# Four shared products moved into the feed-forward's last hidden step, and six experts' weight splits moved to GpSimd

### What is the reference?

```python
x = x + attention(layernorm(x)); x = x + cross_attention(layernorm(x), ctx, mask)
x = x + ffn(layernorm(x))                         # 4096 tokens of 512

def ffn(fx):
    shared_out = swiglu(fx @ w_shared_in) @ w_shared_out
    probs = softmax(fx @ w_gate + gate_bias); top_val, top_idx = top_k(probs, 2)
    hid = swiglu(fx @ w1_shared)                  # one hidden vector for all experts
    routed_out = sum over e of wdense[:, e] * (hid @ w2[e])      # 8 experts, 512 x 512
    return shared_out + routed_out
```

### Which lines change?

`hidden_layers` and `experts` now share buffers (`Bridge`): four source rows, four residual rows, two pairs of parts, four PSUM banks, and semaphores. In the last hidden step the sync queue loads eight `hT` tiles and four x2 tiles; ScalarE and VectorE split six of the tiles; TensorE makes products 0 to 3 after its last pair. `experts` begins its products at 4. ScalarE and VectorE split the weights of experts 0 and 1, GpSimd loads and splits those of experts 2 to 7, and a routed product of the first 47 waits for its own expert's weights alone.

```diff
+class Bridge:
+    ROWS, ACCS, BANKS, MADE, SPLIT = 4, 5, 4, 4, 6
...
+                    def load_first():            # sync queue, last step, ahead of the hT stores
+                        sp.wait_ge(o_low, steps + 2)
+                        sp.wait_ge(turned, R * steps)
...
+                        for g in range(2 * Bridge.ROWS):
+                            if g >= Bridge.ROWS:
+                                sp.wait_ge(bridge.low, g + 1)
+                            sp.dma_start(bridge.rows[:, g % R, :], one(hT, g).rearrange("p c n -> p (c n)")).then_inc(
+                                bridge.src_in[g % Bridge.ROWS], 16)
+                            if g < Bridge.ROWS:
+                                sp.dma_start(bridge.part[:, g, :], one(tokens(x2), g)).then_inc(bridge.part_in[g], 16)
...
+                        if not more:                 # TensorE, after the last pair
+                            for g in range(Bridge.MADE):
+                                first_product(g)
+                    def first_product(g):
+                        pe.wait_ge(bridge.low, g + 1 + Bridge.ROWS)
+                        for c in range(DC):
+                            last = matmul3(pe, bridge.banks[g][:, :], [part_of(g, n)[:, c * P:(c + 1) * P] for n in range(2)],
+                                           [w[:, c, :] for w in ws], c == 0, c == DC - 1)
+                        last.then_inc(bridge.multiplied, 1)
...
+                    def high_first(g):               # ScalarE; VectorE has low_first(g)
+                        act.wait_ge(bridge.src_in[g % Bridge.ROWS], 16 * (g // Bridge.ROWS + 1))
+                        act.activation(part_of(g, 0), bridge.rows[:, g % Bridge.ROWS, :], ACT.Copy).then_inc(bridge.high, 1)
...
+    LOADED_AT, SPLIT_AT = {MADE + 2: 0, MADE + 4: 1}, {MADE + 7: 0, MADE + 10: 1}
...
-                for t in range(FIRST):
-                    load_shared(t, t)
+                for t in range(MADE, FIRST):
                     load_part(t)
-                    if t % 2 and t // 2 < E:
-                        load_weight(t // 2)
+                    if LOADED - MADE + t < FIRST:
+                        load_shared(LOADED - MADE + t, LOADED - MADE + t)
+                    if t in LOADED_AT:
+                        load_weight(LOADED_AT[t])
...
+                def draw_weight(e):                  # GpSimd
+                    if e >= STAGES:
+                        pool.wait_ge(w_low, e - STAGES + 1)
+                    pool.dma_start(w_in[e % STAGES][:, :, :],
+                                   w2[e].rearrange("(c p) n -> p c n", p=P)).then_inc(w_drawn[e % STAGES], 16)
+                def split_weight(e):
+                    pool.wait_ge(w_drawn[e % STAGES], 16 * ((e - OWN_WEIGHTS) // STAGES + 1))
+                    pool.wait_ge(w_low, e)
+                    pool.tensor_copy(weight(0, e), w_in[e % STAGES][:, :, :]).then_inc(w_high, 1)
+                    pool.wait_ge(w_high, e + 1)
+                    pool.tensor_tensor(weight(1, e), w_in[e % STAGES][:, :, :], words(weight(0, e)),
+                                       ALU.subtract).then_inc(w_low, 1)
+                draw_weight(OWN_WEIGHTS)
                 plan.pad(pool, sorted_in, PARTS - 1)
+                for e in range(OWN_WEIGHTS, E):
+                    for more in ((e + 1, e + 2) if e == OWN_WEIGHTS else (e + 2,)):
+                        if more < E:
+                            draw_weight(more)
+                    split_weight(e)
...
                     pe.wait_ge(kept, n + 1)
+                    if part == 0:
+                        pe.wait_ge(w_low, e + 1)
                     product(ROUTED + n, slot, lambda c: [w[:, ds(e, 1), c, :].squeeze(1) for w in wx])
...
                 pe.wait_ge(part_made, FIRST)
+                routed(0, ROUTED_TILES[0])
                 pe.wait_ge(w_low, E)
-                routed(0, ROUTED_TILES[0])
```

More of the change, by code:

```diff
@@ L1882, in pad, with __init__, sem @@
                                     in_offset=None).then_inc(self.padded, 16)
+class Bridge:
+    ROWS, ACCS, BANKS, MADE, SPLIT = 4, 5, 4, 4, 6
+    def __init__(self, nc, ctx, sb):
+        self.rows, self.part = sb("bridge_rows", [P, self.ROWS, D]), sb("bridge_part", [P, self.ROWS, D])
+        self.parts = sb("bridge_parts", [P, DC, BANK], F32R)
+        self.banks = [ctx.enter_context(nc.psum_tensor(f"bridge_ps{i}", [P, BANK], F32)) for i in range(self.BANKS)]
+        def sem(name):
+            return nc.alloc_semaphore(f"bridge_{name}")
+        self.src_in = [sem(f"src_in{i}") for i in range(self.ROWS)]
+        self.part_in = [sem(f"part_in{i}") for i in range(self.ACCS)]
+        self.high, self.low, self.multiplied = sem("high"), sem("low"), sem("multiplied")
 class TileTables:
@@ L1987, in hidden_layers @@
             hidden, hidden_t = sb("hidden", [P, R, D]), sb("hidden_t", [P, DC, BANK])
-            o_in, rows2 = sb("o_in", [P, GROUPS, BANK]), sb("rows2", [P, R, D])
-            nT = [outputs.nT,
-                  [sb("nT_high1", [P, DC, BANK], F32R)[:, :, :], outputs.spare]]
+            o_in, rows2 = bridge.rows, bridge.part
+            nT = [[bridge.parts[:, :, :], outputs.spare], outputs.nT]
             def two_chunks(a):
@@ L2011, in hidden_layers @@
             tables = TileTables(sb, plan)
-            proj_ps = [ps(f"proj_ps{i}", [P, BANK]) for i in range(2)]
-            turn_ps = ps("turn_ps", [P, DC, P])
+            proj_ps, gate_ps = bridge.banks[0:2], bridge.banks[3]
+            turn_ps = bridge.banks[2][:, :].rearrange("p (c n) -> p c n", c=DC)
             pair_ps = [ps(f"pair_ps{i}", [P, 2, BANK]) for i in range(2)]
             first_turn_ps = [pair_ps[r // 2][:, r % 2, :].rearrange("p (c n) -> p c n", n=P) for r in range(R)]
-            gate_ps = ps("gate_ps", [P, BANK])
             setup_in, const = sem("setup_in"), sem("const")
@@ L2044, in residual_of, with part_of @@
                 return rows if s != 1 else o_in
+            def part_of(g, n):
+                if g < Bridge.MADE:
+                    return o_parts[n][:, g, :]
+                return bridge.parts[:, 2 * (g - Bridge.MADE) + n, :]
             with nc.Block() as block:
@@ L2079, in body @@
                             zero_spare_rows(s - 2)
+                        if not more:
+                            load_first()
                         sp.wait_ge(hid, NH * (s + 1) + 3)
@@ L2083, in body @@
                                          hidden_t[:, :, r * P:(r + 1) * P]).then_inc(h_stored, 16)
+                    def load_first():
+                        sp.wait_ge(o_low, steps + 2)
+                        sp.wait_ge(turned, R * steps)
+                        sp.wait_ge(h_stored, 16 * (2 * R + 1 + R))
+                        sp.wait_ge(x2_stored, 48)
+                        for g in range(2 * Bridge.ROWS):
[5 more added lines that the diff above has]
+                                sp.dma_start(bridge.part[:, g, :], one(tokens(x2), g)).then_inc(bridge.part_in[g], 16)
                     def load_piece(n):
@@ L2233, in body @@
                             pair(s, half, n)
+                        if not more:
+                            pe.wait_ge(added, R * steps + 3)
+                            pe.wait_ge(routed, steps + 2)
+                            pe.wait_ge(w_low, len(pieces))
+                            for g in range(Bridge.MADE):
[6 more added lines that the diff above has]
+                        last.then_inc(bridge.multiplied, 1)
+                    pe.sem_inc(bridge.multiplied, 2)
                     pe.sem_inc(projected, 2 * R + 1)
@@ L2274, in body @@
                                 high_piece(LATE_PIECES[0][1])
+                            if not more:
+                                high_first(n)
                         if more == 2:
@@ L2280, in body @@
                             activate(s, n)
+                            if not more and n < Bridge.SPLIT:
+                                high_first(n)
+                    def high_first(g):
+                        act.wait_ge(bridge.src_in[g % Bridge.ROWS], 16 * (g // Bridge.ROWS + 1))
+                        act.activation(part_of(g, 0), bridge.rows[:, g % Bridge.ROWS, :], ACT.Copy).then_inc(bridge.high, 1)
                     act.sem_inc(o_high, 4)
@@ L2411, in set_pads, with low_first @@
                                           ALU.add).then_inc(pads_known, 1)
+                    def low_first(g):
+                        dve.wait_ge(bridge.high, g + 1)
+                        dve.tensor_tensor(part_of(g, 1), bridge.rows[:, g % Bridge.ROWS, :], words(part_of(g, 0)),
+                                          ALU.subtract).then_inc(bridge.low, 1)
                     def next_part(h):
@@ L2442, in body @@
                                 normalize(1)
+                            if not more:
+                                low_first(n)
                         if more == 2:
@@ L2454, in body @@
```

(80 more changed lines are left out.)

4 lines of the change are left out of this document (2 added, 2 removed).

### Where does the old version spend its time?

One profiled execution on the slowest core, in us unless ns is written; L12 is line 12 of the kernel. 1 busy time (PEld: TensorE's weight loads), 2 busy tenths in 40 slices (PEclk: granted clock), 3 DMA queues, 4 the chain that ended last, 5 costly groups with the idle time before them and its releaser, 6 DMA issues. The chain is left out here.

```text
span 3903.8 us, 63757 instructions
## 1 busy us (share of the span) xinstructions
PE 3800.4 (97%) x19160; PEld 2537.3 (65%) x19161; DVE 2406.1 (62%) x6222; ACT 1441.0 (37%) x1793; POOL 1485.6 (38%) x842
## 2 busy tenths in 40 slices
PE   8999999999998999999999999999999999997998
PEld 7888888888877444544445444444444777775886
DVE  6544444444457688888888788888888533434236
ACT  3111111133233454455554455545555222112332
POOL 1000000000013666766677666776664221310034
PEclk9999999999999999999999999999999999998999
DMA  4000000145564322222112222222201433318479
GB/s 156 32 32 32 32 32 32 61 164 184 186 187 162 94 57 55 57 57 48 35 35 57 57 57 57 54 57 57 51 26 41 165 114 127 127 60 296 162 268 347
DMA packets 224713, 381.89 MB, mean 98 GB/s; under 512 B 17544, under 2 KB 102056, under 8 KB 224428
## 3 DMA queue, kind: packets, MB, share of 16 engines
q1 hardware_dynamic: 196044, 307.64, 27.1%
q0 software_dynamic: 13120, 43.00, 2.9%
q10 hardware_dynamic: 15264, 27.79, 1.9%
HBM read 229.71 MB, written 148.66 MB: 97 GB/s over the span
## 5 line engine op out<-in xcount | busy, mean ns | idle before, releaser
L1101 DVE CUSTOM_DVE_ANT_0 xf_unread<-xa_mx_ps,mask_q 128x402 bf16<-128x402 f32 x1984 | 1034.3, 573 | 286.0 <-PE xa_mx_ps L1094 154.3
L1717 ACT ACTIVATE probs<-xa_scores 128x1024 f32<-128x1024 f32 (+1 forms) x416 | 417.2, 1023 | 417.6 <-PE xa_scores L1591 404.9
L1717 ACT ACTIVATE xa_probs<-xa_scores 128x1024 f32<-128x1024 f32 (+1 forms) x416 | 417.1, 1023 | 393.9 <-PE xa_scores L1591 391.7
L1591 PE MATMUL xa_scores<-mask_t,ident_b 128*128 128x512 bf16 (+1 forms) x1664 | 548.9, 387 | 0.0
L1552 POOL TENSOR_TENSOR xa_sums<-xa_sums,xa_probs 128x1024 f32<-128x1024 f32 x220 | 519.7, 2382 | 18.1 <-POOL xa_sums L1552 15.7
L1552 POOL TENSOR_TENSOR xa_sums<-xa_sums,probs 128x1024 f32<-128x1024 f32 x220 | 519.3, 2380 | 18.9 <-POOL xa_sums L1552 15.1
L1094 PE MATMUL xa_mx_ps<-xa_kp,queries 96*128 96x402 f32 x1024 | 366.6, 419 | 0.1
L1094 PE MATMUL xa_mx_ps<-xf_kp,queries 96*128 96x402 f32 x960 | 341.0, 417 | 0.0
L1585 PE MATMUL xa_scores<-queries,xf_kp 97*128 97x512 f32 (+1 forms) x832 | 284.1, 422 | 15.9 <-ACTq L1739 8.2
L1094 PEld LDWEIGHTS xa_mx_ps<-xa_kp,queries 96*128 96x128 f32 x1024 | 181.7, 189 | 173.3 <-DVE xf_maxima L1101 114.4
L1585 PE MATMUL xa_scores<-queries,xa_kp 97*128 97x512 f32 (+1 forms) x832 | 284.6, 423 | 1.8 <-ACT probs L1717 1.8
(11 more groups left out here) (396 smaller groups left out, 7369.8 us busy)
## 6 DMA issues: line engine op xcount, KB each, us to landing
ex_src<-sorted_in SPq DMA_DIRECT2D x78, 256.0 KB, 2.7
sorted_out<-ex_made ACTq DMA_DIRECT2D x78, 256.0 KB, 2.4
queries<-qT_high SPq DMA_DIRECT2D x30, 512.0 KB
xf_kp<-kT_high SPq DMA_DIRECT2D x16, 800.5 KB, 12.8
xa_kp<-kT_high SPq DMA_DIRECT2D x16, 800.5 KB
rows<-in_ctx SPq DMA_DIRECT2D x16, 768.0 KB, 4.8
values<-cxl_v SPq DMA_DIRECT2D x48, 256.0 KB
kT_high<-cxl_kT_high SPq DMA_DIRECT2D x12, 768.0 KB, 4.1
```

What stands on the lines that cost most here:

```text
L1101: return dve.tensor_tensor_reduce(out=unread[slot % 2][:, :], in0=scores[:, 0:MKEYS], in1=mask_q[:, half * QB + qt, MFIRST[kb]:MFIRST[kb] ...
L1591: last = pe.matmul(scores[pr][0:keys, jj, :], ident_b[0:keys, 0:keys], mask_t[0:keys, kt, queries], start=False, stop=True)
L1717: act.activation(prob[ring][pr][0:keys, :, :], scores[pr][0:keys, :, :], ACT.Exp, scale=SCALE).then_inc(exped, 1)
```

### How long did it take before?

| | us |
|---|---|
| median of 3 runs (3917.08 to 3921.48) | 3919.28 |
| the profiled execution's own time | 3905.63 |
| its span | 3903.8 |
| TensorE busy in the span | 3800.4 |
| last VectorE multiply of `hidden_layers` (`hdl_hidden_t`) | starts 3510.65 |
| its `hT` store, first issue | 3511.36 |
| first issue of `experts` (`ex_src<-hT`) | 3517.20 |
| last addition to a shared product of the first 20 | starts 3601.15 |

### What did the forecast say?

The prediction took DMA to bound the 20 shared products, with 35.5 us of TensorE idle; the last shared product would end 27 us earlier and all behind it move up, giving 3892 us, range 3882 to 3903.

### What happened to the run time?

Run time stayed within half a per cent, down by 0.41%.

| | before | after |
|---|---|---|
| median, rounds on one chip | 3921.14 (8 runs) | 3904.63 (3898.75 to 3912.80, 8 runs) |
| ratio, 95% interval | | 0.9959 (0.9944 to 0.9973) |
| profiled execution, its span | 3905.63, 3903.8 | 3909.77, 3907.6 |

The change saves 0.41%, 16 us (11 to 22 by the interval). The forecast was 27 us to 3892 with 3882 to 3903 as the range; the median is 1.6 us outside it. So stages are compared, and the kernel before was profiled again (3920.09 us, span 3918.3).

A forecast was written before the change was run, and what follows sets the result against it.

The forecast's parts named there:

- TensorE is not what limits there, DMA is: In the 20 shared products: TensorE needs 55.6 us, they take 79.8; DMA moves 26 MB at about 325 GB/s.
- The block begins only when TensorE's four early products end, near 3522: Start of the experts block: it waits for four early products (11.1 us); the last shared product then ends near 3574.
- 17 to 19 MB stay, 53 to 58 us: DMA left from the new block's start, 17 to 19 MB or 53 to 58 us, against 16 products, 44.5 us.
- the 6.3 counted out: Traffic leaving the shared-product stage: eight sources, four residuals and at least three weights, 6.3 MB or more.
- at least three: Of the eight expert weights, at least three leave the shared-product stage; the rest of the weights' traffic falls in the routed stretch.
- A sum of bytes tells the time: Shared products: time taken as bytes over DMA rate, 26 MB at about 325 GB/s giving the 80 us.
- All moves up behind it: After the shared products: TensorE bounds the routed stretch, so everything there moves up by the 27 us gained.
- GpSimd near 9 us an expert, no routed product waits: Routed products: subtraction about 4.8 us, copy 3 to 5; TensorE spends some six tiles of 3.4 us an expert.
- The strongest other side, routed products that wait for weights (3930 us): GpSimd's splits start late and run far slower beside VectorE; 27 us lost with 10 more; chance of slower 0.02.

### Why the prediction missed

"The stretch" is the time from the start of VectorE's last multiply in the hidden stage to the start of its last addition to the 20 shared products; "the block" is the `experts` block, from its first DMA issue.

The main cause of the gain: in the kernel before, DMA set the pace of the first 20 shared products. The change takes 5.2 MB out of that part (27.0 to 21.8 MB from the block's start to the last addition) and fills TensorE's 11 us gap at the change of stage with four products. The stretch fell from 91.9 us (second profile of before) to 76.4 us, 15.5 us, and the kernel by 16 (median of 8 runs each). The two halves share it about evenly, by one profile each: with the weights of six experts loaded and split by GpSimd, and no early products, the stretch was 7.8 us shorter. That half moves 2.2 MB less, 6.9 us at 320 GB/s; it also frees VectorE of weight splits, and 2 to 4 us may be due to that, which no run separates.

- *TensorE is not what limits there, DMA is*: right. DMA's share is 0.92 to 0.93 before and after. In the changed kernel, with GpSimd's splits held back to the stretch's end, keeping two weights (2.1 MB) out of the stretch made it 4.1 us shorter (75.5 to 71.4).
- *The block begins only when TensorE's four early products end, near 3522*: right. It began 10.8 us after the last multiply (6.6 us before), which is 3521.4 on the clock of the profile before. Those four products therefore hold back the block's DMA by 4.2 us, with a DMA share of 0.29 meanwhile.
- *17 to 19 MB stay, 53 to 58 us*: this is the step that failed. 21.8 MB stayed, moved in 65.6 us. The sum was wrong in itself: 26 MB less the 6.3 counted out are 19.7 MB, 61 us at 325 GB/s, and by that (an estimate) the time would have been about 3901 us. And I let "at least three" of eight weights leave the stretch, where two did: GpSimd draws weights 2 to 4 as buffers come free and weight 5 at 3583.75, all ahead of the last addition at 3592; weight 6 follows at 3591.73, 0.3 us before it. The first routed loads and the last stores fall in it too. At the measured 332 GB/s the difference to 17 to 19 MB is 8 to 14 us; the last addition came 13 us later than forecast (76.4 against 63.4 us after the last multiply). Holding weights 3 to 7 back to the stretch's end, with GpSimd's splits, gave 5.0 us of it back.
- *A sum of bytes tells the time*: only half right, and the sum left it out. With weights 3 to 7 held back and only a quarter of each later residual tile loaded, 3 MB fewer yet, the stretch moved by 0.8 us. What then held was when the bytes come: two weights of the sync queue, GpSimd's weight 2, the eight padding writes and the first stores, all issued in the block's first 24 us (0.98 share, 360 GB/s), while an early product's 256 KB store took 11.3 us to land and the residual load behind it 11.0 (17.4 us with four more buffers for residual tiles). With the padding and weight 2 held until nine products were added, the stretch was 3.2 us shorter and the addition to product 8 came 7.3 us earlier; four more buffers for residual tiles then gave 2.1 us. That leaves 66.0 against the 63.4 forecast; those 2.6 us were not traced to one cause.
- *All moves up behind it*: right within the scatter. The rest of the kernel took 315.6 us after the change and 314.8 us before it (302.7 us in the first profile of before). Ahead of the stretch the last hidden step, which now also splits six tiles, took 48.3 us and not 47.9, a cost that the forecast put at nothing. By their profiles the two kernels are 10.7 us apart (3918.3 and 3907.6): 15.5 less in the stretch, 4.1 more ahead of it, 0.8 more behind. The start of the stretch varies by 6 us among profiles of the changed kernels, so that 15.5 and the 16 of the medians agree this well is partly chance.
- *GpSimd near 9 us an expert, no routed product waits*: right in effect. A copy took 1.9 us and not the 3 to 5 guessed, a subtraction 4.6 to 4.9 us, 6.5 to 6.8 us an expert, and TensorE has no recorded wait between 3595 and 3762, while GpSimd's last split ends at 3620. Not foreseen: while GpSimd splits, VectorE's own split takes up to 4.0 us and not 0.69. It cost at most 0.9 us of the stretch, which is what holding GpSimd's splits back to its end gave, with 1.0 MB less moved in it as well.
- *The strongest other side, routed products that wait for weights (3930 us)*: it did not come.

### What carries over to other kernels?

Where a stretch is bound by DMA, list each transfer with the moment its issue becomes free, and count it in the stretch if that moment lies inside; a weight that "moved to another engine" still moves its bytes in the same stretch unless something holds it back. Add the count up again at the end: here the total and what was taken from it didn't give the rest. Then look at the first microseconds after a change of stage on their own: bulk transfers that nobody needs yet can delay the few small loads that the next product needs, and here more buffers didn't help while they did (76.9 us for 76.4). Before comparing two profiles to a few microseconds, take the kernel before again, and compare stretches with the same ends.

### What did the runs show of the hardware?

- VectorE's 128x512 subtraction with both inputs in SBUF took 2.42, 4.01 and 2.45 us beside GpSimd's copy or subtraction, 0.69 us alone; GpSimd's subtraction of 2,048 columns took 4.91 us beside it and 4.6 us alone.
- After an idle time of 7.3 us TensorE's granted clock was 0.50 for the next 5 us (1.2 GHz of 2.4), with matmuls 0.43 us apart where 0.23 is usual; so a wait costs more than its length. The windows of the changed kernel, the wait, the 5 us behind it and the 10 after:

```profile
3762.66:3770.00 7.34, 0.00 (x1) 0.01 (x1) 0.83 (x2) 1.68 (x3) 2.50 (x3) 0.70 0.82 298
3770.00:3775.00 5.00, 5.00 (x12) 3.93 (x13) 3.28 (x5) 0.60 (x1) 2.61 (x3) 0.50 0.79 260
3775.00:3785.00 10.00, 10.00 (x50) 8.21 (x49) 3.46 (x6) 3.59 (x6) 3.81 (x5) 0.96 0.90 303
```

- One and the same kernel, the one before, differed by 12 us between two profiles in what follows the first 20 shared products (302.7 and 314.8 us), at granted clocks of 0.990 and 0.989.
